# Cross attention: row maxima of a chunk issued among the projections of the next chunk

## The diff under test

The eight maxima products of chunk c-1 now stand between the projections of chunk c, two behind each projection. In the list of batch j, the last turn of maxima (chunk 3) stands among the three projections of chunk 0 of batch j+1, so that those three of batch 1 stand in `lead`, among the maxima of chunk 2 of batch 0. The last list has none for a following batch. The two uses S of batch j-1 stand behind the first key product of the list of batch j. The load and the split of one context chunk (5) and the start of one more load (6) move ahead of the slots with it.

```diff
--- before.py
+++ after.py
@@ -160,28 +160,38 @@
     s_full, near_added, exp_out, pv_done = sem("s_full"), sem("near_added"), sem("exp_out"), sem("pv_done")
     o_copied, o_norm = sem("o_copied"), sem("o_norm")
 
+    def projected(j, c):
+
+        yield (j, c, "K", 0), 1.3
+        yield (j, c, "V", 0), 1.0
+        yield (j, c, "K", 1), 1.3
+        if len(CHUNKS[c]) > 2:
+            yield (j, c, "V", 1), 1.0
+
     def uses_of(j):
 
-        for c in range(NC):
-            yield (j, c, "K", 0), 1.3
-            yield (j, c, "V", 0), 1.0
-            yield from (((j, c, "A", p), 0.8) for p in range(2))
-            yield (j, c, "K", 1), 1.3
-            yield from (((j, c, "A", p), 0.8) for p in range(2, 4))
-            if len(CHUNKS[c]) > 2:
-                yield (j, c, "V", 1), 1.0
-            yield from (((j, c, "A", p), 0.8) for p in range(4, PAIRS))
-        yield from (((j, 0, "S", i), 0.6) for i in range(2))
-
-    def projections(c):
-        return [(0, c, "K", 0), (0, c, "V", 0), (0, c, "K", 1)] + [(0, c, "V", 1)] * (len(CHUNKS[c]) > 2)
+
+        for c in range(1, NC + 1):
+            wide = list(projected(j, c) if c < NC else projected(j + 1, 0) if j + 1 < B else ())
+            narrow = [((j, c - 1, "A", p), 0.8) for p in range(PAIRS)]
+            yield from wide[0:1]
+            if c == 1 and j > 1:
+                yield from (((j - 1, 0, "S", i), 0.6) for i in range(2))
+            for n in range(1, 4):
+                yield from narrow[2 * n - 2:2 * n] + wide[n:n + 1]
+            yield from narrow[6:8]
+        if j == B - 1:
+            yield from (((j, 0, "S", i), 0.6) for i in range(2))
+
+    def projections(c, j=0):
+        return [use for use, _ in projected(j, c)]
 
     def maxima(c):
         return [(0, c, "A", p) for p in range(PAIRS)]
 
     def mixed(wide, narrow):
 
-        return [x for n in range(len(wide)) for x in wide[n:n + 1] + narrow[2 * n:2 * n + 2]]
+        return [x for n in range(4) for x in wide[n:n + 1] + narrow[2 * n:2 * n + 2]]
 
 
     MASK = [("mask", 0)]
@@ -189,8 +199,8 @@
     QUERY = [[("query", 2 * g + half) for g in range(HG)] for half in range(2)]
     NEARK, NEARQ = [("dT", i) for i in range(4)], [("dN", i) for i in range(4)]
     lead = (MASK + projections(0) + NEARK + projections(1)[:1] + TURN[0] + projections(1)[1:] + NEARQ + QUERY[0]
-            + projections(2) + TURN[1] + mixed(QUERY[1], maxima(0)) + mixed(projections(3), maxima(1)) + maxima(2) + maxima(3)
-            + [(0, 0, "S", i) for i in range(2)])
+            + projections(2) + TURN[1] + mixed(QUERY[1], maxima(0)) + mixed(projections(3), maxima(1))
+            + mixed(projections(0, 1), maxima(2)) + maxima(3) + [(0, 0, "S", i) for i in range(2)])
     ahead = [use for use in lead if len(use) == 2]
 
     FIRST, LAST = -LEAD, NKT * B + 5
@@ -584,7 +594,7 @@
 
     def lead_splits(use):
 
-        return [use[1] + 1] if use[2:] == ("K", 0) else []
+        return [use[0] * NC + use[1] + 1] if use[2:] == ("K", 0) else []
 
     with nc.Block() as block:
         @block.sync
@@ -616,6 +626,7 @@
                 sp.wait_ge(q_out, 4 * half + 4)
                 sp.dma_start(s["q_store"].ap()[:, :, c], qD[:, :, c]).then_inc(q_stored, 16)
                 sp_chunk(sp, 4 + half)
+            sp_chunk(sp, 6)
             for g in range(FIRST, NKT * B):
                 if is_slot(g + 2) and batch_tile(g + 2)[1] % 2 == 0:
                     sp_keys(sp, g + 2)
@@ -643,6 +654,7 @@
             pool_split(pool, 4)
             pool_mask(pool, 1)
             pool_query_hi(pool, 1)
+            pool_split(pool, 5)
             for g in range(FIRST, NKT * B):
                 for x in splits(g):
                     pool_split(pool, x)
```

## What the kernel has to compute

```
q = layernorm(x) @ Wq.T            # 16 batches x 64 queries, 16 heads of 16
k, v = ctx @ Wk.T, ctx @ Wv.T      # 1601 keys per batch
scores = q . k + relative_bias     # then the mask
x = x + softmax(scores) @ v @ Wo.T
```

## The kernel as it stood

| what | value |
|---|---|
| median of three executions | 1419.54 us |
| the profiled execution | 1420.67 us |
| its span in the profile | 1418.8 us |
| TensorE matmul busy over the span | 1318.5 us, 93% |
| VectorE busy | 966.5 us, 68% |
| ScalarE busy | 848.6 us, 60% |
| GpSimd busy | 633.2 us, 45% |
| mean granted TensorE clock | 0.96 of full speed |

### Its profile

One profiled execution on the slowest core, in us unless ns is written; L12 is line 12 of the kernel. 1 busy time (PEld: TensorE's weight loads), 2 busy tenths in 40 slices (PEclk: granted clock), 3 DMA queues, 4 the chain that ended last, 5 costly groups with the idle time before them and its releaser, 6 DMA issues. The chain is left out here.

```text
span 1418.8 us, 35940 instructions
## 1 busy us (share of the span) xinstructions
PE 1318.5 (93%) x14426; PEld 1134.4 (80%) x14426; DVE 966.5 (68%) x2482; ACT 848.6 (60%) x1562; POOL 633.2 (45%) x502
## 2 busy tenths in 40 slices
PE   6889999999999999999999967758979999999997
PEld 5578988898898889888988846646868888888885
DVE  7466676667757776777677425325978888888887
ACT  4357767767777777677777736655634444444442
POOL 2624343443334333433342014332147776777764
PEclk9989999999999999999999968768989999999998
DMA  4423323233323333232222241000011011110000
GB/s 128 121 50 81 79 75 80 74 78 79 83 72 79 77 78 77 61 99 77 63 74 63 56 171 62 2 1 1 1 60 61 1 60 60 60 38 23 1 1 30
DMA packets 70293, 86.47 MB, mean 61 GB/s; under 512 B 18304, under 2 KB 56944, under 8 KB 68848
## 3 DMA queue, kind: packets, MB, share of 16 engines
q1 hardware_dynamic: 70128, 84.18, 21.4%
HBM read 54.78 MB, written 3.15 MB: 41 GB/s over the span
## 5 line engine op out<-in xcount | busy, mean ns | idle before, releaser
L458 ACT ACTIVATE pT<-ps,mcols 128x512 f32<-128x512 f32 (+1 forms) x416 | 309.1, 775 | 94.1 <-PE ps L391 56.6
L514 POOL TENSOR_TENSOR cL<-ctx,cH 128x512 fp32r<-128x512 f32 (+1 forms) x64 | 122.9, 1921 | 441.1 <-ACT cH L417 359.3
L470 DVE TENSOR_TENSOR kHL<-ps,kHL 64x512 fp32r<-64x512 f32 (+2 forms) x256 | 146.7, 573 | 191.0 <-ACT kHL L430 186.5
L477 DVE CUSTOM_DVE_ANT_0 ps<-ps,mneg 128x512 f32<-128x512 f32 (+1 forms) x384 | 231.9, 650 | 33.7 <-PE ps L354 31.3
L390 PE MATMUL ps<-qh,kHL 128*128 128x256 f32 (+1 forms) x832 | 218.9, 286 | 0.1
L391 PE MATMUL ps<-q,k 128*128 128x256 f32 (+1 forms) x832 | 214.5, 281 | 0.0
L354 PE MATMUL ps<-kHL,qh 128*128 128x512 f32 (+2 forms) x512 | 174.7, 374 | 8.8 <-issue 5.2
L1498 ACT ACTIVATE f_part<-late_ps,f_gate 128x256 f32<-128x256 f32 x256 | 107.4, 471 | 112.1 <-PE late_ps L1608 112.1
L1457 POOL TENSOR_TENSOR f_acc<-f_acc,f_part 128x512 f32<-128x512 f32 x128 | 165.4, 1292 | 14.5 <-ACT f_part L1498 14.5
L1515 DVE SCALAR_TENSOR_TENSOR f_vh<-late_ps,f_gate,f_vh 128x128 f32<-128x128 f32 x448 | 157.2, 351 | 21.0 <-PE late_ps L1580 0.8
L390 PEld LDWEIGHTS ps<-qh,kHL 128*128 128x128 f32 (+1 forms) x832 | 153.7, 185 | 8.1 <-ACT pT L458 1.6
(11 more groups left out here) (201 smaller groups left out, 2923.9 us busy)
## 6 DMA issues: line engine op xcount, KB each, us to landing
k<-kHL SPq DMA_DIRECT2D x192, 128.0 KB, 2.4
ctx<-in_ctxT SPq DMA_DIRECT2D x32, 512.0 KB, 4.5
vraw<-in_vw SPq DMA_DIRECT2D x8, 1024.0 KB, 5.1
oraw<-in_ow SPq DMA_DIRECT2D x8, 1024.0 KB, 7.1
ctx<-in_ctxT SPq DMA_DIRECT2D x16, 321.0 KB, 4.0
ctx<-in_ctxT SPq DMA_DIRECT2D x16, 256.0 KB, 4.2
m<-in_mask SPq DMA_DIRECT2D x16, 200.1 KB, 4.1
q_store<-pT SPq DMA_DIRECT2D x2, 1024.0 KB, 4.9
```

What stands on the lines that cost most here:

```text
L458: act.activation(pT[0:kw, g % PTR, c], psS[0:kw, u % 3, :], ACT.Exp, bias=s["mcols"][0:kw, 1, t, b:b + 1], scale=s["mcols"][0:kw, 0, t, b: ...
L470: v.tensor_tensor(kHL[par][other, 2 * i + g, k0:k0 + w], bank(n)[rows, 0:w], kHL[par][rows, 2 * i + g, k0:k0 + w].bitcast(F32), ALU.subtra ...
L477: v.tensor_tensor_reduce(bank(n)[:, 0:w], bank(n)[:, 0:w], bias, 1.0, -3e38, ALU.add, ALU.max, mx[:, par, i, c:c + 1]).then_inc(maxed, 1)
```

## Measured

Slower: a run takes 1.9% more time than it did.

The changed kernel took 1446.02 us (median of four executions, 1442.99 to 1446.77), the kernel before 1419.7 us in the same series: a ratio of 1.0191, 95% interval 1.0162 to 1.0220. The change made the kernel 26.3 us slower. The profiled execution took 1442.99 us with a span of 1441.2 us.

The account below looks back on a forecast made before the run. TensorE was taken to bound the kernel from about 78 to 830 us, VectorE the part ahead of the slots. Gains of 0.8 + 1.6 + 1.5 + 4, about 8 us, took 1419.5 to 1411.5 us; range 1402 to 1419 us.

Parts of the forecast that it names:

- The step that failed: In the slots: maxima spread evenly between wide projections, no product needing fresh keys; 4 us of 9.5 us waits gained.
- The way to the other side: Chunk 3's turn: TensorE waits about 0.5 us twice in 15 passes, 15 us lost, 1430.5 us; slower by over 0.5%: 0.08.
- The 4 us of gain in the slots: Key products wait 9.5 us in 14 passes for a bank a value projection held; 4 us counted as gained.
- The lead: Ahead of the slots, bound by VectorE: 0.8 us net from moved projections, 1.6 us wait, 1.5 us clock; 4 gained.
- VectorE's added work: In the lead: two added pairs of low-part subtractions at 0.88 us a pair, 1.8 us.
- The 1.61 us wait in front of a maxima product: In the lead: wait for just-projected keys goes, since that product's keys are now a chunk old; 1.6 us gained.
- the 1.5 us for the clock: In the lead: matmuls filling the maxima stretch may keep the clock up or delay its fall; 1.5 us gained.
- the 2.6 us of projections: Three projections, 24 matmuls estimated at 0.11 us each, leave the TensorE-bound part for the lead; 2.6 us.

## Looking back

### Why the prediction was wrong

The forecast was 1411.5 us, a gain of 8 us; the time rose by 26.3 us to 1446.0 us.

**The main cause** was nowhere in the sum. Once a batch, the denominator use (a small TensorE product, then a reciprocal and a multiplication on VectorE) is inserted at the head of the third slot. The change did not touch that line, but moved what stands around it: the insertion now fell between the first and the second maxima product behind a wide key projection. It made a value projection wait 1.05 us for that key product's bank and the next key projection wait 1.05 us for a maximum held up on VectorE by the reciprocal and the multiplication, 13.6 us each in 13 batches. With this one insertion moved to the end of its slot and nothing else, the kernel took 1413.73 us, 32.3 us less, and the period of a batch fell from 49.97 to 47.65 us.

The two waits have different causes. With a copy of 0.42 us in place of the reciprocal of 1.75 us, and the insertion where the change had left it, the wait for the maximum was gone, the wait of the value projection stayed at 13.7 us, and the kernel took 1425.43 us in one execution. So the one comes from the time on VectorE and the other from the turn among the banks.

**The step that failed** is "the maxima are now spread evenly between wide projections, and no product needs fresh keys", from which I took the waits of the slots to shrink, and counted 4 us as gained there. Instead the period of a batch grew from 48.03 to 49.97 us, by 1.94 us, about 27 us in 14 batches. The sentence is true of the data and not of the banks. Four banks go round, so any product placed fourth behind a key product waits until ScalarE and VectorE have read that key product, even when it needs none of its values. In the plain order the fourth use comes after two maxima products and a value projection. With one more use between, it is the value projection itself, and nothing long covers the 2.8 us from the end of the key product (about 341.7 us) to its release (344.5 us). I never listed the uses of a slot with the insertions in them.

The row that the 4 us came from had pointed at the insertion. In the kernel before, key projections waited for a bank that a value projection held, 14 times between 100 and 780 us, once a batch, and each time about 1 us behind the product of the denominator use, which took the turn in between. I read this wait as one of the old order of maxima and projections. The change ended it, and put two longer ones in its place behind the same insertion.

**The way to the other side** that I named, VectorE crowded between narrow projections of chunk 3, had the right kind of mechanism (waits for a bank, VectorE behind) at the wrong place. The profile lists no such wait at chunk 3. The price I gave it, 15 us, was half of what the collision cost at chunk 2, and the chance of slower, 8%, was too small for a reordering in which four engines follow one list.

**The 4 us of gain in the slots** came out near its size once the collision was out of the way, but its reason is not shown. With the denominator use at the end of its slot the period of a batch was 47.65 us against 48.03 us before, by these two starts of cm, four batches apart, in that kernel:

```profile
320.12 0.19 DVE L492 TENSOR_REDUCE cm<-mx 128x8 fp32r<-128x32 f32 x1
...
510.70 0.19 DVE L492 TENSOR_REDUCE cm<-mx 128x8 fp32r<-128x32 f32 x1
```

That is 0.38 us a batch or 5.7 us in 15. The wait of key projections for a bank held by a value projection is gone, but it stood behind the denominator use, which this kernel has moved too, and of its 9.5 us before, counted in weight loads, the matmuls stood only 3.8 us. So the nearness of 4 and 5.7 us is partly luck. What I had not priced: the shift behind the key product brought a new wait of 8 us for that product's bank, and spared a wait of 15.2 us for the last maxima, which appears when the shift is put in front of the key product and the denominator use is left where it was (1456.46 us against 1446.02 us).

**The lead** did not gain what I counted. For VectorE's added work I had 1.8 us; cm was formed at 78.93 us against 76.86 us, 2.1 us later, but in four other kernels with the same lead it came between 77.56 and 80.92 us, so the agreement of two profiles proves little. The 1.61 us wait in front of a maxima product is gone. But the 1.5 us for the clock failed. These rows of the changed kernel's timeline lie behind the idle time in which the shift waits for cm, as in the kernel before (L371 is the shift, L351 a key projection, L358 a value projection, L400 a score):

```profile
79.26 1.94 PE L371 MATMUL ps<-identr,cm 128*128 128x128 f32 x8 [1.48 <-DVE cm L492]
...
81.53 0.63 PE L351 MATMUL ps<-cL,wH 128*128 128x512 f32 x1
...
84.52 0.42 PE L358 MATMUL ps<-wH,cL 128*128 128x256 f32 x1
84.73 0.41 PE L358 MATMUL ps<-wH,cH 128*128 128x256 f32 x1
...
88.37 0.28 PE L400 MATMUL ps<-qh,kHL 128*128 128x256 f32 x1
```

Starts 0.21 us apart are the half pace of 1.2 GHz, here until 85.6 us. The fall only came later: the granted clock was 0.89 and 0.86 in the two stretches from 60 and from 80 us, against 0.82 and 0.92 before. And it now met a key projection of 512 columns instead of one of 256. The row of the kernel before for the second stretch:

```profile
80.00:100.00 20.00, 17.32 (x168) 15.80 (x168) 13.46 (x37) 13.48 (x22) 7.12 (x3) 0.92 0.31 74
```

The first score of the slots started at 88.37 us against 86.17 us. So the front lost 2.2 us, to be set against the 2.6 us of projections that the slots no longer hold.

What stays open: which of the new order, the shorter list and the moved denominator use itself gives the 5.5 us by which the kernel with the moved denominator use beats the kernel before. The old order with that insertion moved was not run. The first score started at 87 to 90 us in kernels whose lead is the same, so differences of 2 us in the front can't be told apart in single profiles.

### What to carry to other kernels

When several lists are merged by a program, print the merged order before judging a change of one of them, with everything that is inserted by position; an insertion that was harmless can land behind another product. In a rotation of n buffers, ask for each long producer what stands n places behind it and how much work covers the reading, with the extra uses counted in. An operation that holds a consumer engine for long, here a reciprocal of 1.75 us, belongs behind the short ones that release buffers.

### What the hardware showed that was not expected

The multiplication behind the reciprocal has one shape (128x256 float32, both inputs and the output in SBUF) and took very different times: 0.42 us with the denominator use at the end of its slot, 0.75 us as the median of the kernel before, 1.78 us in the changed kernel. In the kernel with 0.42 us the GpSimd row below had ended before 341.62 us; in the changed kernel GpSimd's subtraction ran from 346.02 to 348.41 us and the multiplication, begun at 346.90, ended at 348.68 us, 0.27 us after it. This holds throughout: in the kernel before, the changed one and those with the denominator use moved or the reciprocal left out, each multiplication that began while a GpSimd subtraction ran ended 0.27 to 0.29 us behind that subtraction, whether it lasted 0.75, 0.78, 0.85, 1.39, 1.78 or 2.40 us, and each that met none took 0.42 or 0.43 us.

```profile
338.71 2.40 POOL L559 TENSOR_TENSOR q<-qb,qh 128x1024 fp32r<-128x1024 f32 x1
```

The Trainium skill, "GPSIMD Engine Reference", section 1 (Specifications), says that GpSimd's interfaces to SBUF are shared with VectorE, with contention for VectorE instructions that have two SBUF inputs. The multiplication is such an instruction, and this case's traces agree: 1.78 us beside GpSimd, 0.42 us without. No run here varied GpSimd's work alone, so this is a reading of traces and not an isolated effect. It lengthened the block on VectorE that held up the key projection by 1.36 us, more than the 1.05 us that the key projection waited. So I estimate from these rows that this wait would not have been there without the overlap with GpSimd; no run shows it.

The reciprocal took 1.75 us where a copy of the same shape, also out of PSUM, took 0.42 us. The Trainium skill, "VectorE: DVE Perf Modes", section "First, the fixed hardware budget", describes the reciprocal as an iterative divide with a repeat count of 8. That it takes longer than a copy agrees with this; the factor measured here is 4.2.
